# A tower kernel's router, residual and closing sums rearranged: results named by lower and higher expert, the residual in every-fourth order, turned rows and logits in one product

## The chip, the cores and the metric

The kernel runs on one core of a Trainium2 chip. The metric is the device time of one execution in microseconds. A core has five engines with their own instruction queues: TensorE (PE in the rows; PEld is its weight load), VectorE (DVE), ScalarE (ACT), GpSimd (POOL) and SyncE (SP, which here only starts transfers). They run in parallel and meet through semaphores; an instruction that waits holds up everything behind it on its own engine.

## The reference

The part that matters, shortened (8 experts, each token goes to two of them):

```
h = patches(x) @ tok_W + tok_b                    # x: 128 x 750 x 32; h: 128 x 92 x 128, 11776 tokens
h = h + attention(layernorm(h))                   # 8 heads, then a product with Wlt (1024 x 128)
t = layernorm(h)
gates = softmax(t @ Wr + br)                      # 8 gates a token
top_vals, top_idx = top_k(gates, 2);  top_vals = top_vals / top_vals.sum()
out = h + sum over the two chosen e of top_val_e * (relu(t @ W1[e] + b1[e]) @ W2[e] + b2[e])
```

## The kernel before

It works in four parts, one after the other, and everything is float32 (a product is made as three products of split halves, `three`, or as transposes and full products).

**Part one** (functions inside `steps_first`) makes the embedding and the attention for 32 groups of 4 sequences in 8 steps each. ScalarE keeps the embedding of a group as `hT` (feature by token, L830), SyncE stores it to `h_scratch` (L441), GpSimd scales the softmax (`scale_prob`, L635).

**Part two** (`steps_second`, `chunk`) goes over 23 chunks of 512 tokens. While chunk c is routed, the attention rows of chunk c+1 are turned and projected, in 8 steps j on three engines: TensorE turns 4 blocks (`turn_a`, L1573) and projects two steps later (`project`, L351 to L353, L1582); ScalarE keeps the turned block's upper half (`keep_aTh`, L924), VectorE its rest (`keep_aTl`, L1164, steps 0 to 5), and the projection of a step needs both. VectorE adds the residual to the finished projection (`keep_h1`, L1174, written as `h`). The token of the attention row order is every fourth one, so this add reads the residual `hch` with a stride of four. TensorE turns `h1` to token rows (`turn_h`, L1593) and makes the router's logits and the mean (`logits`, L1600). VectorE copies the mean (`lean`, L1180), ScalarE keeps the residual rows (`keep_res`, L950, into `h1tok`), sums squares (L931, needs `lean`), VectorE and GpSimd make the inverse root (L1185, L761), and VectorE picks the two experts in a chain of small instructions in which each waits for the one before through the semaphore `route` (`link`): `take_logits` to `chosen`, L1200 to L1230. The row addresses and weights follow one chunk later (`weigh`, L1240 to L1243; `rows_of`, L1248 to L1253). GpSimd scatters two copies of each token's row to the region of its experts (L770).

The order of an engine's work around the change is written by hand in `chunk` of each engine. On VectorE a chunk is: h; step 0: aT_l, `weigh` and `rows_of` of the chunk before; step 1: aT_l, `lean`; steps 2 to 5: aT_l (variance at step 4); then the routing chain in steps 5 to 7; then the next chunk's h. On ScalarE: aT_h at every step, behind it at step 1 the residual rows, at steps 2 and 3 the squares, at the last step the scaled rows `trow`.

**Part three** (`tiles`) runs 53 tiles of 512 rows through their expert: 8 first tiles, one for each expert, then the rest in the order of the experts, and fillers last. The inputs give 51 tiles with rows and 2 fillers; expert 7, the last, has the tiles 46 to 50 of the rest. GpSimd scatters the weighed results to `y_scratch` (L797).

**Part four** waits until the results of all real tiles have landed (L577), loads both results of every token (`load_y`, L589, 46 transfers of 256 KB), adds them to the residual (`add_first` on VectorE, L1409 and for the first six chunks L1412; `add_second` on GpSimd, L808) into six output buffers `outs`, and ScalarE sends them (`send`, L1023). The input slots hold 12 chunks, so a load waits for the sum of 12 chunks before.

Of the kernel before, what the change touches and what calls it, by code (L numbers as in the profile page):

```python
# [5 lines left out]
ALU = mybir.AluOpType  # L6
# [6 lines left out]
P = 128  # L13
# [35 lines left out]

ROWW = D + 2  # L50
# [9 lines left out]
FIN = 12  # L60
FIRST = 6
OUTS = 6
BOTH = 6
# [6 lines left out]
REST = TILES - NE  # L70
TABLE_SET = 7
# [27 lines left out]
def build(nc, x, tok_w, tok_b, wq, wk, wv, wlt, wr, br, w1, b1, w2, b2, out):  # L99
# [3 lines left out]
    y_dram = nc.dram_tensor("y_scratch", (Y_ROWS, D), F32, kind="Internal").ap()  # L103
    ax_in = ax_dram.rearrange("(b f h i) -> b f h i", f=D, h=H, i=S)
# [3 lines left out]
    with ExitStack() as ctx, nc.allow_non_contiguous_dma("biases once"):  # L108
# [3 lines left out]
        def sem(name):  # L112
# [7 lines left out]
        before = sb("before", [P, P])  # L120
        closing = ExitStack()
        ylt = sb("ylt", [P, 2, 2, RT, D], stack=closing)
# [3 lines left out]
        wlt_f = sb("wlt_f", [P, AC - HL, D])  # L126
        w1s = sb("w1s", [D, NE, W1B], F32R)
# [7 lines left out]
        wrc = sb("wrc", [D, NE + 1])  # L135
# [10 lines left out]
        unhidden = ExitStack()  # L146
        yhid = sb("yhid", [P, 2, 2, RT, D], stack=unhidden)
        unhidden.close()
# [42 lines left out]
        val = sb("val", [D, 2, GB, HH, S], stack=first)  # L191

# [14 lines left out]
        fillers = sb("fillers", [1, 2])  # L207
        real = sb("real", [1, 2], I32)
# [11 lines left out]
        lean = sb("lean", [P, RT], stack=second)  # L220
# [11 lines left out]
        top = sb("top", [P, 8, RT], stack=second)  # L232
# [36 lines left out]
        yroom = sb("yroom", [P, 4, 2, RT, D], stack=fourth)  # L269
        sb("tin_room", [P, (2 * W1B + WRING * WB + XRING * TR * ROWW) - 4 * 2 * RT * D], stack=fourth)  # L270
        outs = sb("outs", [P, OUTS, RT, D], stack=fourth)
        osb = [outs[:, s] for s in range(OUTS)]
        sb("ytok_room", [P, 2 * TR * D], stack=fourth)
        yearly = sb("yearly", [P, 4, 2, RT, D], stack=fourth)
        yin = [room[:, s] for room, n in ((yearly, 4), (ylt, 2), (yroom, 4), (yhid, 2)) for s in range(n)]
# [3 lines left out]
        bank = [ctx.enter_context(nc.psum_tensor(f"bank{i}", [P, 512], F32)) for i in range(8)]  # L279
        front_ps, score_ps, probT_ps, mix_ps, val_ps = bank[0:2], bank[2:4], bank[4:6], bank[6], bank[7]  # L280
        opening_x, opening_z = ((front_ps[1], bank[2]), (bank[4], bank[5])), (front_ps[1], bank[2], bank[3], bank[4])
        turn_ps, proj_ps, tok_ps = (bank[0], bank[1], bank[4], bank[7]), bank[2], bank[3]
        count_ps, logit_ps = bank[5], bank[6]
        lg_ps = logit_ps[:, 0:RT * (NE + 1)].rearrange("p (r e) -> p r e", r=RT)
# [12 lines left out]
        x_in = [sem("x_in0"), sem("x_in1")]  # L297
        xT_done, xT_kept, h_done, h_kept, h_out = (sem(n) for n in ("xT_done", "xT_kept", "h_done", "h_kept", "h_out"))
# [18 lines left out]
        lg_done, route, mask_kept, gap_kept, gapexp_kept, count_done, posi_kept = (sem(n) for n in (  # L317
            "lg_done", "route", "mask_kept", "gap_kept", "gapexp_kept", "count_done", "posi_kept"))
# [15 lines left out]

        y_in = [sem(f"y_in{i}") for i in range(FIN)]
        sum1_kept, sum2_kept, real_kept = sem("sum1_kept"), sem("sum2_kept"), sem("real_kept")
        out_sent = [sem(f"out_sent{i}") for i in range(OUTS)]

# [5 lines left out]
        NR = 20  # L344
# [36 lines left out]

        def chunks_of(step):

            for c in range(NCH):
                step(c, c // FIN, c % FIN)

# [40 lines left out]
        def _(sp):  # L427
# [10 lines left out]
            def store_h(g):  # L438
                at_least(sp, h_kept, g + 1)
                dst = h_dram[:, g * GT:(g + 1) * GT] if isinstance(g, int) else h_dram[:, bass.ds(g * GT, GT)]  # L440
                sp.dma_start(dst, hT[:]).then_inc(h_out, 16)  # L441

            def load_a(c, i, q):

                at_least(sp, aT_done, AC * (c - 1))
                at_least(sp, h1_kept, c - 1)
                if isinstance(c, int):
                    rows, cols = ax_rows[c * CT:(c + 1) * CT, :], h_dram[:, c * CT:(c + 1) * CT]
                else:
                    rows, cols = ax_rows[bass.ds(c * CT, CT), :], h_dram[:, bass.ds(c * CT, CT)]  # L450
                sp.dma_start(arow[q][:], rows.rearrange("(p r) n -> p r n", p=P)).then_inc(a_in[q], 16)
                sp.dma_start(hch[q][:], cols).then_inc(a_in[q], 16)
# [104 lines left out]
            def tile(n, i, q):  # L557
# [11 lines left out]
                if not isinstance(n, int) or n + 2 < TILES:  # L569
# [3 lines left out]
            sp.wait_ge(real_kept, 2)  # L573
            sent = [sp.value_load(real[0:1, half:half + 1], min_val=16 * TR * (2 * T // TT // 2),
                                  max_val=16 * TR * ((TILES + 1 - half) // 2)) for half in (0, 1)]
            for half in (0, 1):
                sp.wait_ge(y_out[half], sent[half])  # L577

            def rows(ap, c, first):
                sl = slice(first + c * CT, first + (c + 1) * CT) if isinstance(c, int) else bass.ds(c * CT + first, CT)  # L580
                return ap[sl, :].rearrange("(p r) d -> p r d", p=P)

            def load_y(c, i, q):
                at_least(sp, sum2_kept, c - FIN + 1)
                if isinstance(c, int) and c == FIRST:
                    sp.wait_ge(hid_done, FC * TILES)
                    sp.wait_ge(part_done, FC * TILES)
                for choice in (0, 1):
                    sp.dma_start(yin[q][:, choice], rows(y_dram, c, (1 - choice) * T)).then_inc(y_in[q], 16)  # L589
# [1129 lines left out]
```

## Time and profile before

| | us |
|---|---|
| median of 3 runs (1650.81 to 1654.66) | 1654.32 |
| profiled execution, its own time | 1642.94 |
| its span, first to last instruction | 1640.8 |
| part one, to about | 808 |
| part two, to about | 1170 |
| part three, to about | 1583 |
| part four, to the end | 1640.8 |

In the profiled execution TensorE is busy 88% of the span, VectorE 72%, ScalarE 62%, GpSimd 49%. These shares are means over four parts with different limits. The profiled execution is 11.4 us below the median of the runs; what lies outside its span is 2.1 us.

### The profile page before, as it was taken

The numbers are of one execution on the slowest core, as the hardware profiler recorded it, in microseconds if no ns is written. First come the engines' busy times: TensorE is split into PE (matmuls) and PEld (weight loads), VectorE is DVE, ScalarE is ACT, GpSimd is POOL, SyncE is SP. The second block draws the span as 40 slices with busy tenths as digits, with TensorE's granted clock in tenths as the row PEclk, the third lists the DMA queues.
The fourth block names the chain that finished last, engine by engine and source line by source line (L and its number), as shares of the span: only waits on it lengthen the run. The fifth ranks groups of instructions, "written<-read, shape, count | busy, mean of one in ns | idle before, by whom it ended". The sixth has DMA issues, their size and how long they took to land.

```text
span 1640.8 us, 31758 instructions
## 1 busy us (share of the span) xinstructions
PE 1446.2 (88%) x7902; PEld 1160.9 (71%) x7902; DVE 1187.4 (72%) x3088; ACT 1015.0 (62%) x2283; POOL 797.0 (49%) x887
## 2 busy tenths in 40 slices
PE   5999999999999999999898788778689989989860
PEld 4778888888888888888676666666467777767740
DVE  3998998998998998998877666656555555545553
ACT  2778878887887887887766555555444444444430
POOL 1674444443444444444246655555735555555545
PEclk9999999999999999999999899988789999999985
DMA  3323222222222122222377754545466666656568
GB/s 83 135 84 141 84 83 93 77 95 84 74 101 81 72 101 82 84 87 74 146 244 242 239 206 157 202 151 192 148 217 218 209 214 209 225 201 211 207 214 318
DMA packets 115925, 249.58 MB, mean 152 GB/s; under 512 B 15504, under 2 KB 70944, under 8 KB 112928
## 3 DMA queue, kind: packets, MB, share of 16 engines
q1 hardware_dynamic: 94640, 209.63, 36.1%
q0 software_dynamic: 14368, 32.25, 6.0%
q10 hardware_dynamic: 6864, 7.09, 1.2%
q8 instruction: 22, 0.36, 0.1%
q14 instruction: 31, 0.25, 0.0%
HBM read 100.78 MB, written 92.56 MB: 118 GB/s over the span
## 4 chain that ended last, share of the span: by engine, by line
PE 73%; issue 7%; DVE 6%; another core or an unknown queue 4%; DMA 4%; ACT 3%; POOL 2%; SPq 1%; ACTq 0%; DVEq 0%; POOLq 0%
PE bank L351 16%; PE bank L353 15%; PE bank L352 14%; PE bank L1508 9%; PE bank L1439 5%; PE bank L1533 4%; PE bank L1573 3%; PE bank L1670 1%; PE bank L1429 1%; PE bank L1582 1%; PE bank L1645 1%; ACT aT_h L924 1%; DMA yroom<-y_scratch 1%; DMA yearly<-y_scratch 1%
## 5 line engine op out<-in xcount | busy, mean ns | idle before, releaser
L635 POOL TENSOR_TENSOR prob<-expo,inv 92x368 f32<-92x368 f32 x256 | 205.0, 801 | 417.2 <-DVE inv L1123 417.2
L797 POOL DMA_INDIRECT y_scratch<-ytok,tin x212 | 206.1, 972 | 195.9 <-DVE ytok L1377 103.6
L1368 DVE SCALAR_TENSOR_TENSOR hid_l<-bank,hid_h 128x512 fp32r<-128x512 f32 x212 | 145.8, 691 | 169.9 <-ACT hid_h L986 105.6
L986 ACT ACTIVATE hid_h<-bank 128x512 fp32r<-128x512 f32 x212 | 126.3, 598 | 192.0 <-PE bank L353 162.6
L770 POOL DMA_INDIRECT sorted_scratch<-trow,posi x184 | 180.7, 982 | 113.5 <-issue 85.0
L1508 PE MATMUL bank<-z,xnT 128*92 128x368 f32 x512 | 200.1, 472 | 0.0
L1116 DVE TENSOR_REDUCE peak<-bank 92x4 f32<-92x368 f32 x256 | 136.1, 532 | 72.3 <-PE bank L1508 72.2
L846 ACT ACTIVATE z<-bank 128x368 f32<-128x368 f32 x256 | 122.1, 477 | 64.4 <-PE bank L353 56.9
L885 ACT ACTIVATE w2s<-bank 128x368 fp32r<-128x368 f32 x256 | 122.5, 479 | 45.8 <-PE bank L353 40.9
L892 ACT ACTIVATE expo<-cent 92x368 f32<-92x368 f32 x256 | 130.2, 508 | 30.6 <-DVE cent L1128 28.1
L1164 DVE TENSOR_TENSOR aT_l<-bank,aT_h 128x512 fp32r<-128x512 f32 x138 | 94.6, 690 | 70.9 <-ACT aT_h L924 62.8
L924 ACT ACTIVATE aT_h<-bank 128x512 fp32r<-128x512 f32 x138 | 82.0, 603 | 97.2 <-PE bank L1573 64.6
L1143 DVE TENSOR_TENSOR w2s<-bank,w2s 128x368 fp32r<-128x368 f32 x256 | 136.1, 532 | 5.5 <-ACT w2s L885 2.4
L1128 DVE TENSOR_TENSOR cent<-bank,peak 92x368 f32<-92x368 f32 x256 | 136.4, 533 | 1.0
L1136 DVE TENSOR_TENSOR probT_l<-bank,probT_h 92x368 fp32r<-92x368 f32 x256 | 134.9, 527 | 1.8 <-ACT probT_h L873 1.8
L1109 DVE TENSOR_REDUCE total<-expo 92x4 f32<-92x368 f32 x256 | 133.6, 522 | 0.5 <-ACT expo L892 0.3
L901 ACT ACTIVATE val<-bank 128x368 f32<-128x368 f32 x256 | 120.5, 471 | 17.0 <-PE bank L353 16.4
L1533 PE MATMUL bank<-ident,prob 92*92 92x92 f32 x1024 | 123.4, 242 | 0.2 <-POOL prob L635 0.2
L351 PE MATMUL bank<-probT_h,xtok_h 92*128 92x368 f32 x256 | 114.0, 445 | 10.3 <-DVE w2s L1143 7.5
L1573 PE MATMUL bank<-ident,arow 128*128 128x128 f32 x736 | 121.0, 291 | 1.7 <-DMA hch<-h_scratch 1.6
L1573 PEld LDWEIGHTS bank<-ident,arow 128*128 128x128 f32 x736 | 97.7, 153 | 32.8 <-issue 14.7
L873 ACT ACTIVATE probT_h<-bank 92x368 fp32r<-92x368 f32 x256 | 119.7, 468 | 0.3
(202 smaller groups left out, 3872.4 us busy)
## 6 DMA issues: line engine op xcount, KB each, us to landing
ax_scratch<-val SPq DMA_DIRECT2D x64, 736.0 KB, 3.5
arow<-ax_scratch SPq DMA_DIRECT2D x23, 2048.0 KB
w1t<-w1s SPq DMA_DIRECT2D x53, 512.0 KB
w2t<-w2s SPq DMA_DIRECT2D x53, 512.0 KB
tin<-sorted_scratch SPq DMA_DIRECT2D x53, 260.0 KB
xin<-in_x_dram SPq DMA_DIRECT2D x32, 372.0 KB
h_scratch<-hT SPq DMA_DIRECT2D x32, 184.0 KB, 7.2
hch<-h_scratch SPq DMA_DIRECT2D x23, 256.0 KB
```

The costliest lines, as they stand in the source:

```text
L351: mm(dst, wh, vh, start=start, stop=False)
L352: mm(dst, wh, vl, start=False, stop=False)
L353: return mm(dst, wl, vh, start=False, stop=stop)
L635: nc.gpsimd.tensor_tensor(prob[:, k % 2], expo[:, k % 2], inv[:, k % 2].unsqueeze(2).to_broadcast([S, HH, S]), ALU.mult).then_inc(prob_kep ...
L770: pool.indirect_dma_start(out=sorted_dram, out_offset=bass.IndirectOffsetOnAxis(ap=posi[:, q, choice, r:r + 1], axis=0), in_=trow[:, q, ch ...
L797: pool.indirect_dma_start(out=y_dram, out_offset=bass.IndirectOffsetOnAxis(ap=tin[:, b, r, D:D + 1].bitcast(I32), axis=0), in_=ytok[:, b % ...
L1116: V.tensor_reduce(peak[:, k % 2], sc, AX_X, ALU.max).then_inc(peak_kept, 1)
L1128: V.tensor_tensor(cent[:, k % 2], sc, peak[:, k % 2].unsqueeze(2).to_broadcast([S, HH, S]), ALU.subtract).then_inc(cent_kept, 1)
L1368: V.scalar_tensor_tensor(hid_l[:, f], hid_ps[f][:], 0.0, hid_h[:, f].bitcast(F32), ALU.max, ALU.subtract).then_inc(hidl_kept, 1)
L1508: mm(score_ps[k % 2][0:S, 0:GT], xnT[:, q, b * S:(b + 1) * S], z[:, b, half * HH:(half + 1) * HH, :], start=True, stop=True).then_inc(scor ...
L1533: ins = nc.tensor.transpose(probT_ps[kt % 2][0:S, m * S:(m + 1) * S], prob[:, kt % 2, m], ident[0:S, 0:S])
L1573: ins = nc.tensor.transpose(turn_ps[j % TURNS][:, r * P:(r + 1) * P], arow[q][:, r, j * P:(j + 1) * P], ident[:])
```

## The change

Four edits.

1. **Results named by lower and higher expert.** `one[:, 0]` now marks the chosen expert with the lower number and `one[:, 1]` the one with the higher; the weights are sorted into the same order. A lower result can't come from expert 7, so SyncE waits for the tiles below the last expert (`below_last`), loads all 23 lower results, then waits for all real tiles and loads the 23 higher ones. The slots now suffice for all but two loads: 12 early ones and 32 in `ywide`, which lies over the split expert weights and so waits for the last weight load.
2. **Sums in place.** Both results are added into `h1tok` itself, 16 chunks on VectorE and 7 (9, 11 to 21) on GpSimd, each engine doing both sums of its chunks.
3. **Residual in every-fourth order.** GpSimd copies `hT` to `hP` in that order in part one (`turn_round`), the store and load of the residual use it, and `keep_h1` reads without a stride. The store's runs become 368 bytes, the load's 512.
4. **Turned rows and logits in one product.** `turnw` is the identity beside the router's weights; one product of 137 columns for each 128 tokens takes the place of the transpose and the logits' product. Its result fills two banks, VectorE copies the logits and the mean together (`lgraw`), and ScalarE's `keep_res` now waits for that copy.

In the diff the first line is ScalarE's `keep_h`, and the `add_both` that is shown is GpSimd's; VectorE's is the same with its own semaphores.

```diff
-                at_least(act, h_out, 16 * g)
+                at_least(act, hp_kept, g)
...
+            def turn_round(g):
+                pool_waits((h_kept, g + 1), (h_out, 16 * g))
+                nc.gpsimd.tensor_copy(hP[:], hT[:].rearrange("d (t r) -> d r t", r=RT)).then_inc(hp_kept, 1)
...
+                if k == 1 and exists(g + 1):
+                    turn_round(g + 1)
                 if exists(g):
                     scale_prob(g, k)
...
             def keep_res(c, q):
-                at_least(act, res_done, c + 1)
+                at_least(act, lean_kept, c + 1)
...
-                V.tensor_tensor(h1[:, q].rearrange("d (r p) -> d r p", r=RT), proj_ps[:].rearrange("d (r p) -> d r p", r=RT),
-                                hch[q][:].rearrange("d (p r) -> d r p", r=RT), ALU.add).then_inc(h1_kept, 1)
+                V.tensor_tensor(h1[:, q], proj_ps[:], hch[q][:], ALU.add).then_inc(h1_kept, 1)
...
             def keep_lean(c):
-                at_least(dve, lg_done, c + 1)
+                at_least(dve, res_done, c + 1)
                 at_least(dve, square_kept, 2 * c)
-                V.tensor_copy(lean[:].unsqueeze(2), lg_ps[:, :, NE:NE + 1]).then_inc(lean_kept, 1)
+                V.tensor_copy(lgraw[:].rearrange("p (a b) e -> p a b e", a=2), hl_ps[:, :, :, D:LW]).then_inc(lean_kept, 1)
...
+            def mark_in_order(c):
+                step_no[0] += 1
+                V.tensor_tensor(top[:, 8], top[:, 4], top[:, 5], ALU.max).then_inc(route, 1)
+                link(c, V.tensor_tensor(top[:, 9], top[:, 4], top[:, 5], ALU.min))
+                link(c, V.tensor_tensor(one[:], rank[:].unsqueeze(1).to_broadcast([P, 2, RT, NE]),
+                                        top[:, 8:10].unsqueeze(3).to_broadcast([P, 2, RT, NE]), ALU.is_equal))
...
-                gate = [trow[:, q, choice, :, D + 1:D + 2] for choice in (0, 1)]
-                ratio = top[:, 3].unsqueeze(2)
+                both = [P, 2, RT]
                 mine = trow[:, q, :, :, D:D + 1].bitcast(I32)
+                step_no[0] += 2
+                V.tensor_tensor(top[:, 10], top[:, 4], top[:, 5], ALU.is_gt).then_inc(route, 1)
+                V.tensor_tensor(top[:, 11], top[:, 5], top[:, 4], ALU.is_gt).then_inc(route, 1)
                 link(c, V.tensor_scalar(top[:, 6], top[:, 3], 1.0, None, ALU.add))
-                link(c, V.reciprocal(gate[1], top[:, 6].unsqueeze(2)))
+                step_no[0] += 1
+                V.reciprocal(top[:, 7], top[:, 6]).then_inc(route, 1)
                 V.tensor_scalar(mine, mine, 2 * CT, None, ALU.add)
-                V.tensor_tensor(gate[0], gate[1], ratio, ALU.mult)
+                link(c, V.tensor_tensor(top[:, 8:10], top[:, 10:12], top[:, 3].unsqueeze(1).to_broadcast(both), ALU.max))
+                V.tensor_tensor(trow[:, q, :, :, D + 1:D + 2].rearrange("p k r o -> p k (r o)"), top[:, 8:10],
+                                top[:, 7].unsqueeze(1).to_broadcast(both), ALU.mult)
...
             def turn_h(c, q):
                 at_least(pe, h1_kept, c + 1)
                 at_least(pe, trow_kept, 2 * c)
                 at_least(pe, res_kept, c)
                 for r in range(RT):
-                    ins = nc.tensor.transpose(tok_ps[:, r * D:(r + 1) * D], h1[:, q, r * P:(r + 1) * P], ident[:])
+                    ins = mm(hl_ps[:, r // 2, r % 2], h1[:, q, r * P:(r + 1) * P], turnw[:], start=True, stop=True)
                 ins.then_inc(res_done, 1)
-
-            def logits(c, q):
-                at_least(pe, mask_kept, c)
-                for r in range(RT):
-                    ins = mm(lg_ps[:, r], h1[:, q, r * P:(r + 1) * P], wrc[:], start=True, stop=True)
-                ins.then_inc(lg_done, 1)
...
+            for half in (0, 1):
+                sp.wait_ge(y_out[half], below_last[half])
+            for c in range(NCH):
+                if c == EARLY:
...
+                load_y(c, low_in[c], T)
             for half in (0, 1):
                 sp.wait_ge(y_out[half], sent[half])
+            for c in range(NCH):
+                if c >= WIDE - (NCH - EARLY):
+                    sp.wait_ge(dve_low, c - (WIDE - (NCH - EARLY)) + 1)
+                load_y(c, high_in[c], 0)
...
+            def add_both(n, c):
+                pool_waits((res_kept, NCH), (y_in[c], 32))
+                res = h1tok[:, c * RT:(c + 1) * RT]
+                nc.gpsimd.tensor_tensor(res, res, low_in[c], ALU.add).then_inc(pool_low, 1)
+                pool.wait_ge(pool_low, n + 1)
+                nc.gpsimd.tensor_tensor(res, res, high_in[c], ALU.add).then_inc(pool_sum, 1)
```

On ScalarE in part two, the step 1 to step 2 of one chunk (`h1tok` is the residual rows of `keep_res`, `aT_h` the kept blocks of the next chunk, `square` the sums of squares). Before:

```order
L924 ACTIVATE aT_h<-bank 128x512 [waits proj_done,aT_done]
L950 ACTIVATE h1tok<-bank 128x512 [waits res_done]
L924 ACTIVATE aT_h<-bank 128x512 [waits proj_done,aT_done]
L931 ACTIVATE square,varB<-bank,lean 128x128 [waits rstd2_kept,lean_kept]
L931 ACTIVATE square,varB<-bank,lean 128x128
```

And in the changed kernel:

```order
L941 ACTIVATE aT_h<-bank 128x512 [waits proj_done,aT_done]
L967 ACTIVATE h1tok<-pair_ps 128x512 [waits lean_kept]
L941 ACTIVATE aT_h<-bank 128x512 [waits proj_done,aT_done]
L948 ACTIVATE square,varB<-pair_ps,lgraw 128x128 [waits rstd2_kept,lean_kept]
L948 ACTIVATE square,varB<-pair_ps,lgraw 128x128
```

Nothing changed places; the residual rows now wait for VectorE's copy, and the aT_h of step 2 stands behind them.

On VectorE in part two, from the end of a chunk's routing chain over the next h to the weights (`top` holds small results of four values a row, `one` the marks, `h` is `keep_h1`). Before:

```order
L1214 TENSOR_REDUCE top<-key 128x4 [waits route]
L1215 TENSOR_TENSOR one<-rank,top 128x32 [waits route]
L1223 TENSOR_TENSOR mask_line<-one 128x32 [waits route]
L1224 TENSOR_TENSOR top<-top 128x4
L1230 TENSOR_REDUCE upto<-mask_line 128x32 [waits route]
L1174 TENSOR_TENSOR h<-bank,hch 128x512 [waits a_in1,proj_done]
L1164 TENSOR_TENSOR aT_l<-bank,aT_h 128x512 [waits proj_done,aTh_kept]
L1240 TENSOR_SCALAR top<-top 128x4 [waits goal_kept,gapexp_kept]
L1241 RECIPROCAL trow<-top 128x4 [waits route]
L1242 TENSOR_SCALAR trow<-trow 128x8 [waits route]
L1243 TENSOR_TENSOR trow<-trow,top 128x4
```

And in the changed kernel, first the end of the chain, then the weights:

```order
L1240 TENSOR_TENSOR top<-top 128x4 [waits route]
L1241 TENSOR_TENSOR top<-top 128x4
L1242 TENSOR_TENSOR one<-rank,top 128x64 [waits route]
L1251 TENSOR_TENSOR mask_line<-one 128x32 [waits route]
```

```order
L1268 TENSOR_TENSOR top<-top 128x4 [waits goal_kept,gapexp_kept]
L1269 TENSOR_TENSOR top<-top 128x4
L1270 TENSOR_SCALAR top<-top 128x4
L1272 RECIPROCAL top<-top 128x4 [waits route]
L1273 TENSOR_SCALAR trow<-trow 128x8
L1274 TENSOR_TENSOR top<-top 128x8
L1275 TENSOR_TENSOR trow<-top 128x8 [waits route]
```

Two small instructions came in ahead of h, where the mark of the second expert has given way to a mark of both, and three in `weigh` behind it.

On SyncE at the end of part three (`w1t` is the last tile's weights, `yearly`, `ylt`, `ywide` the slots of the results). Before:

```order
L517 DMA w1t<-w1s 128x1024
L589 DMA yearly<-y_scratch 128x512 [waits y_out1,y_out0]
L589 DMA ylt<-y_scratch 128x512 x4
L589 DMA yroom<-y_scratch 128x512 [waits part_done,hid_done]
L589 DMA yearly<-y_scratch 128x512 [waits sum2_kept]
```

And in the changed kernel:

```order
L520 DMA w1t<-w1s 128x1024
L582 DMA yearly<-y_scratch 128x512 [waits y_out1,y_out0]
L582 DMA ylt<-y_scratch 128x512 x4
L582 DMA ywide<-y_scratch 128x512 [waits w2_in1,w2_in0,w2_in2,w1_in1,w1_in0]
L582 DMA ywide<-y_scratch 128x512 [waits y_out1,y_out0]
L582 DMA yearly<-y_scratch 128x512 [waits dve_low] x2
```

The wait for all real tiles has moved behind 23 loads, and the first wait on `y_out` is now the one for the tiles below expert 7.

## Rows read from the trace of the kernel before

**Rows 1.** Busy time by engine, parts two and four (windows); last columns: granted clock, DMA share, GB/s

```profile
808.00:1170.00 362.00, 298.54 (x1618) 231.37 (x1618) 235.67 (x809) 202.78 (x521) 200.42 (x216) 0.92 0.56 195
1583.00:1641.00 58.00, 2.58 (x12) 1.34 (x10) 24.51 (x31) 0.89 (x2) 29.75 (x25) 0.54 0.86 321
```

**Rows 2.** Waits in part two: us in total, times, longest

```profile
DVE aT_l L1164 <- ACT aT_h L924: 60.5, 66, 3.7
PE bank L351 <- DVE aT_l L1164: 35.7, 20, 4.5
DVE h L1174 <- remote: 11.7, 4, 3.0
ACT square L931 <- DVE lean L1180: 7.2, 7, 1.7
```

**Rows 3.** VectorE's timeline over chunk 1: start, duration, line

```profile
845.72 1.08 DVE L1174 TENSOR_TENSOR h<-bank,hch 128x512 f32<-128x512 f32 x1
...
848.92 0.69 DVE L1164 TENSOR_TENSOR aT_l<-bank,aT_h 128x512 fp32r<-128x512 f32 x1
849.53 0.15 DVE L1180 COPY lean<-bank 128x4 f32<-128x4 f32 x1
849.60 0.68 DVE L1164 TENSOR_TENSOR aT_l<-bank,aT_h 128x512 fp32r<-128x512 f32 x1
...
853.54 0.21 DVE L1200 SCALAR_TENSOR_TENSOR shift<-lean,rstdB 128x4 f32<-128x4 f32 x1
...
856.35 0.19 DVE L1215 TENSOR_TENSOR one<-rank,top 128x32 f32<-128x32 f32 x1
856.57 0.19 DVE L1223 TENSOR_TENSOR mask_line<-one 128x32 fp32r<-128x32 f32 x1
...
857.09 1.09 DVE L1174 TENSOR_TENSOR h<-bank,hch 128x512 f32<-128x512 f32 x1
```

**Rows 4.** ScalarE's timeline over the same chunk

```profile
847.60 0.60 ACT L950 ACTIVATE h1tok<-bank 128x512 f32<-128x512 f32 x1
848.84 0.60 ACT L924 ACTIVATE aT_h<-bank 128x512 fp32r<-128x512 f32 x1 [0.64 <-PE bank L1573]
849.71 0.37 ACT L931 ACTIVATE square<-bank,lean 128x128 f32<-128x128 f32 x1 [0.28 <-DVE lean L1180]
```

**Rows 5.** TensorE's timeline over the same chunk

```profile
846.86 0.66 PE L1593 MATMUL bank<-ident,h 128*128 128x128 f32 x4
847.35 0.96 PE L1600 MATMUL bank<-wrc,h 128*128 128x9 f32 x8
848.16 0.64 PE L1573 MATMUL bank<-ident,arow 128*128 128x128 f32 x4
...
855.07 1.88 PE L1582 MATMUL bank<-aT_f,wlt_f 128*128 128x512 f32 x4
```

**Rows 6.** GpSimd's timeline in part one, one step's scaling

```profile
455.85 0.80 POOL L635 TENSOR_TENSOR prob<-expo,inv 92x368 f32<-92x368 f32 x1 [2.50 <-DVE inv L1123]
```

**Rows 7.** Groups by line: GpSimd's casts of part one (busy us, mean ns | idle)

```profile
L654 POOL CAST xtok_h<-xtok 92x512 fp32r<-92x512 f32 x32 | 19.5, 611 | 0.2 <-POOL xtok L649 0.2
```

**Rows 8.** SyncE's timeline at the end of part three

```profile
1569.78 0.49 SPq L517 DMA_DIRECT2D w1t<-w1s  x1
1583.28 3.73 SPq L589 DMA_DIRECT2D yearly<-y_scratch  x8
```

**Rows 9.** Sums of part four on VectorE and GpSimd, timeline

```profile
1587.83 0.69 DVE L1412 TENSOR_TENSOR outs<-outs,yearly 128x512 f32<-128x512 f32 x1
...
1602.45 1.26 POOL L808 TENSOR_TENSOR outs<-outs,yroom 128x512 f32<-128x512 f32 x1 [0.64 <-DVE outs L1409]
...
1603.03 1.23 DVE L1409 TENSOR_TENSOR outs<-yroom,h1tok 128x512 f32<-128x512 f32 x1 [0.66 <-DMA yroom<-y_scratch]
...
1631.03 1.26 POOL L808 TENSOR_TENSOR outs<-outs,yhid 128x512 f32<-128x512 f32 x1 [0.68 <-DVE outs L1409]
```

**Rows 10.** Ten microseconds of part four (windows, columns as in rows 1)

```profile
1610.00:1620.00 10.00, 0.00 (x0) 0.00 (x0) 4.53 (x5) 0.00 (x0) 6.84 (x6) 0.50 1.05 405
```

More of the change, by code:

```diff
@@ L59 @@
 Y_ROWS = 2 * T + (NE + SPARE) * TT
[L60 to L63, printed above, removed]
+EARLY = 12
+WIDE = 32
+BY_POOL = tuple(range(9, 23, 2))
 MOST = T // TT
@@ L70 @@
 REST = TILES - NE
+BY_DVE = tuple(c for c in range(NCH) if c not in BY_POOL)
 TABLE_SET = 7
@@ L126, in build @@
         wlt_f = sb("wlt_f", [P, AC - HL, D])
+        last = ExitStack()
+        ywide = sb("ywide", [P, WIDE, RT, D], stack=last)
+        last.close()
         w1s = sb("w1s", [D, NE, W1B], F32R)
@@ L219, in build @@
         sb("behind_tiles", [P, 1072], stack=second)
-        lean = sb("lean", [P, RT], stack=second)
+        lgraw = sb("lgraw", [P, RT, NE + 1], stack=second)
+        lean = lgraw[:, :, NE]
         varB = sb("varB", [P, RT], stack=second)
@@ L231, in build @@
         place = sb("place", [P, RT, NE], stack=second)
-        top = sb("top", [P, 8, RT], stack=second)
+        top = sb("top", [P, 12, RT], stack=second)
         base = sb("base", [P, NE], stack=second)
@@ L572, in _ @@
             tiles(sp, tile)
-            sp.wait_ge(real_kept, 2)
-            sent = [sp.value_load(real[0:1, half:half + 1], min_val=16 * TR * (2 * T // TT // 2),
-                                  max_val=16 * TR * ((TILES + 1 - half) // 2)) for half in (0, 1)]
+            sp.wait_ge(real_kept, 4)
+            most = [16 * TR * ((TILES + 1 - half) // 2) for half in (0, 1)]
+            below_last, sent = ([sp.value_load(real[0:1, k, half:half + 1], min_val=16 * TR * (NE // 2), max_val=most[half])
+                                 for half in (0, 1)] for k in (0, 1))
@@ new lines, in load_y @@
+            def load_y(c, slot, first):
+                sp.dma_start(slot, y_dram[first + c * CT:first + (c + 1) * CT, :].rearrange("(p r) d -> p r d", p=P)
+                             ).then_inc(y_in[c], 16)
+            for half in (0, 1):
+                sp.wait_ge(y_out[half], below_last[half])
+            for c in range(NCH):
+                if c == EARLY:
+                    for k in (0, 1):
+                        sp.wait_ge(w1_in[k], 16 * ((TILES - k + 1) // 2))
+                    for k in range(WRING):
+                        sp.wait_ge(w2_in[k], 16 * ((TILES - k + WRING - 1) // WRING))
+                load_y(c, low_in[c], T)
@@ L576, in _ @@
             for half in (0, 1):
                 sp.wait_ge(y_out[half], sent[half])
[L579 to L589, printed above, removed]
```

154 lines of the change are left out of this document (77 added, 77 removed).

## The prediction

> **What bounds the kernel now.** I read the page first and cut the span where its engines change, into the four parts of the table above. Part one isn't moved by more than a copy, part three not at all; parts two and four are. The view by windows [rows 1] shows what differs there. In part two (362 us for 23 chunks) no engine is full: TensorE 298.5 us, VectorE 235.7, ScalarE 202.8. In part four TensorE is done and DMA takes 0.86 of its engines' time.
>
> In part two I went to the waits [rows 2] and the timelines of an undisturbed chunk. The reader should see a ring: TensorE's projection waits for aT_l (35.7 us in all), aT_l waits for ScalarE's aT_h (60.5 us). In chunk 1 VectorE itself has next to no gap: h at 845.72, the routing chain from 853.54, the next h at 857.09, 11.37 us later [rows 3]. On average a chunk takes 362/23 = 15.7 us; the rest is waits that the profile puts on "remote" (11.7 us before h alone), waits between the engines, and stretches in which the granted clock falls to the lower of its levels, 1.2 GHz, since the mean is 0.92 of 2.4 GHz [rows 1, 2]. In part four I read the sums and the DMA rate: 405 GB/s with the engines full [rows 10].
>
> **Part one: the copy and the store.** GpSimd gets 32 copies of 128x368. The trace has no strided copy on this engine; its plain cast of 92x512 takes 0.61 us [rows 7], so 0.44 us by elements is the low end. VectorE's strided h takes 1.08 us where the plain aT_l of the same shape takes 0.69 [rows 3], a factor of 1.57, which makes 0.69 us the high end. The copy stands ahead of step 1's scaling, where GpSimd idles 2.50 us waiting for VectorE [rows 6]; if hT is written within that time, 0.69 of it is free, and I take 0. If hT came so late that a third of the copy, some 0.25 us, stood out, that would come 32 times: 8 us is the upper bound. SyncE's store waits for the copy, with a whole group's time until the next copy wants the buffer back: 0.
>
> **Part two, VectorE.** h loses its stride: 1.08 to 0.69, -0.39 us. `weigh` gets three instructions more. A linked one costs 0.22 us from start to start (L1215 to L1223), an unlinked one 0.07 (lean to aT_l) [rows 3]; two of the comparisons and a regrouped link make +0.24. The end of the chain swaps one linked instruction of 32 elements for an unlinked and a linked one of 4 and a linked one of 64: +0.32. Per chunk the sum is +0.17 us, 0.15 less than the chain's growth, because the lean copy comes 0.15 us earlier after h than before.
>
> **Part two, ScalarE: the wait that moved.** This is the largest term. Before, the residual rows start 1.88 us after h (847.60), aT_h of step 2 at 3.12 (848.84), and both are done when lean arrives at 3.81; the squares follow it [rows 3, 4]. Now the residual rows wait for lean, and behind them stand aT_h of step 2, then the squares, then the aT_h of steps 3 to 7. In the new chunk lean starts at 3.81 - 0.15 = 3.66 and is done by 3.85; the residual rows start at 3.9, aT_h of step 2 half a microsecond later at 4.4, done at 5.0; so VectorE's aT_l of step 2 starts at 5.05, not 3.88 (849.60). That is 1.2 us late. VectorE waits there with an empty hand, and behind aT_l stand the other blocks, the variance, the whole routing chain and the next h; TensorE's projection of step 2 and the steps after it wait for that aT_l.
>
> How often does it count? In 7 chunks ScalarE already waited for lean with everything ahead of it done, 1.0 us on average (7.2 us) [rows 2]: there I charge all of it, 7 x 1.2 = 8.4 us. In the other 15 that have a chunk behind them ScalarE came to the squares after lean, because a "remote" wait or a block turned late had held it, or TensorE ran at its lower clock and ended last; some of the 1.2 is absorbed, I take a quarter, 4.5 us. Sum 13 us; bounds 0 and 22 x 1.2 = 26. The chain's 0.32 us is full where the next h follows the chain and nothing where another wait ends last: bounds 0 and 7, I take half, 3.5.
>
> **Part two, TensorE.** Four transposes and eight logit instructions took 847.35 - 846.86 = 0.49 and 848.16 - 847.35 = 0.81 us from start to start [rows 5]. The new product is not in the trace. It is a full product like the logits', eight instructions, two for each 128 tokens. The nearest full product with many columns, four instructions of 512, takes 1.88 us [rows 5]; by columns that is 8 x 0.47 x 137/512 = 1.0 us. If all of the logits' 0.81 were weight loads that nothing hides, it would be 1.8. The row of 512 columns has its loads in it and shows no gap, so I take 1.05, a gain of 0.25; the other end, 0.5 us more a chunk, is 11 us and lies in the last rival. But TensorE waits for aT_l afterwards, so in the sum it is 0; with h's 0.39 it would be worth 0.64 us a chunk if TensorE's own chain from h ended last (a rival). Part two: **+16.5 us**.
>
> **Part four.** SyncE issues its last weight load at 1569.78 and today's first result load at 1583.28 [rows 8]; the results below expert 7 are there long before (its tiles 46 to 50 come last), so 23 loads move up by up to 13 us. Traffic is the same: 46 loads and 23 stores of 256 KB, 18.1 MB, 45 us at 405 GB/s [rows 10]. If traffic were all, the end would come about 13 us earlier.
>
> It isn't all. Every chunk still needs two sums, and none starts before the higher result is in, at about 1589 to 1590, against 1587 today. Alone a sum takes 0.69 us on VectorE and 1.26 on GpSimd. But VectorE's sum that starts at 1603.03, inside GpSimd's of 1602.45 to 1603.71, takes 1.23: it ends 0.55 us after GpSimd does, so it stood still until then [rows 9]. Sums of the two engines don't overlap. The new split is 32 on VectorE and 14 on GpSimd: 32 x 0.69 + 14 x 1.26 = 39.7 us in a row, less up to 0.14 for each of VectorE's that comes straight behind one of GpSimd's, some 38.5. From 1590 the last sum ends at 1628.5; today it ends at 1631.03 + 1.26 = 1632.3. I take **-4 us** with the store behind it a little faster in a quieter queue; bounds 0 and -14.
>
> The Trainium skill ("SBUF — State Buffer", section "Who interferes with whom") says the same more widely: a VectorE instruction with two SBUF inputs and a GpSimd instruction that reads SBUF take one shared port by an exclusive lock, and the one that starts second stands still for the whole of the first. The trace agrees for VectorE behind GpSimd (1.23 against 0.69); it has no sum of GpSimd behind one of VectorE. By that rule GpSimd's would stretch too, and the sum stays at 39.7 us.
>
> **Sum.** 0 + 13 + 3.5 + 0 - 4 = +12.5 us. The profiled execution would go from 1642.94 to 1655.4. The median of the runs is 11.4 us above it; I add the same to it: 1654.3 + 12.5 = **1667**.
>
> **Rivals.**
> *TensorE's chain ends the chunk (the other side).* If what closes a chunk is h, the turned rows and the projection in a row, the aT_l delay is hidden and each chunk gains 0.64 us: 22 x 0.64 = 14, and with part four 18: 1636. For it: TensorE is the busiest engine of part two, and its clock falls there. Against: in chunk 1 the next h follows the routing chain, not the projection. It turns on one number: a mean chunk below 15.7 us.
> *Part four is bound by traffic.* If the sums fit beside each other, the end is 14 us earlier: +16.5 - 14 = +2.5, 1657, no change to be measured. For it: today's DMA is full. Against: the 1.23 us.
> *The waits absorb most of it.* With part two at +5, the sum is +1: 1655.
> *The delay counts in full.* 26 + 7 - 4 = +29: 1683; a product of 1.8 us that nothing covers goes the same way.
>
> **Chances.** Forecast 0.50; TensorE's chain 0.18; traffic 0.12; absorbed 0.10; in full 0.10. A measurement of this kernel can tell about 0.3%, 5 us. The forecast and "in full" are slower (0.60). TensorE's chain is faster (0.18), and so is a third of the traffic case, where part two costs less than I say (0.04). The rest, 0.18, is the same. The forecast's own range is 1660 to 1676; the range of 8 in 10 runs from 1642, which leaves out most of the TensorE case, to 1684.
>
> **What would show it.** In part two: the residual rows beginning right after the copy of the logits, 3.9 us after h; aT_l of step 2 about 5 us after h, with an idle time that ends on aT_h; a mean chunk of 16.4 us; the product near 1.05 us. In part four: the first result load at about 1571, the last sum at about 1628 of today's clock, VectorE's sums of 1.2 us beside GpSimd's. In part one: no change. I am wrong if ScalarE's residual rows wait and yet aT_l isn't late at the end of the chunk, or if the two engines' sums run side by side.

## The result, and the profile after

The changed kernel takes 1.0049 of the time before, with a 95% interval of 1.0029 to 1.0069 over 38 runs of each, side by side. On the median of before in that series, 1647.75 us, that is 8.1 us slower, 4.8 to 11.4. The median of the changed kernel is 1653.13 us; the two medians alone differ by 5.4 us, near the low end of that interval. Forecast were 12.5 us more on 1654.32, that is 1667: the sign held and the size was too large. The 1653.13 us lie below the forecast's own range of 1660 to 1676, and inside the wide one of 1642 to 1684. About half of the distance to 1667 is the base, which was 6.6 us above the median of the longer series. The profiled execution took 1645.93 us with a span of 1644.0.

Parts two and four of the changed kernel, with the columns of [rows 1]; both windows follow the parts, which lie later than before:

```profile
808.00:1184.00 376.00, 297.60 (x1516) 225.16 (x1516) 236.29 (x917) 202.19 (x526) 200.44 (x217) 0.90 0.56 189
1594.00:1644.00 50.00, 2.30 (x10) 1.10 (x9) 36.24 (x34) 0.69 (x1) 29.92 (x22) 0.57 0.82 309
```

The engines do no more work in part two than before; they wait more. The waits of part two, as in [rows 2]:

```profile
DVE aT_l L1184 <- ACT aT_h L941: 69.4, 82, 2.9
PE bank L358 <- DVE aT_l L1184: 62.0, 42, 4.3
ACT h1tok L967 <- DVE lgraw L1199: 47.2, 22, 4.6
```

The third is new, in 22 chunks, and TensorE's wait for aT_l has grown from 35.7 to 62.0 us. Chunk 1 on VectorE, to be laid beside [rows 3]:

```profile
847.18 0.68 DVE L1194 TENSOR_TENSOR h<-bank,hch 128x512 f32<-128x512 f32 x1
...
850.31 0.69 DVE L1184 TENSOR_TENSOR aT_l<-bank,aT_h 128x512 fp32r<-128x512 f32 x1
850.92 0.18 DVE L1199 COPY lgraw<-pair_ps 128x36 f32<-128x36 f32 x1
852.25 0.69 DVE L1184 TENSOR_TENSOR aT_l<-bank,aT_h 128x512 fp32r<-128x512 f32 x1 [1.15 <-ACT aT_h L941]
...
855.83 0.15 DVE L1219 SCALAR_TENSOR_TENSOR shift<-lgraw,rstdB 128x4 f32<-128x4 f32 x1
...
859.62 0.68 DVE L1194 TENSOR_TENSOR h<-bank,hch 128x512 f32<-128x512 f32 x1
```

The same chunk on ScalarE, as in [rows 4]:

```profile
851.14 0.60 ACT L967 ACTIVATE h1tok<-pair_ps 128x512 f32<-128x512 f32 x1 [2.23 <-DVE lgraw L1199]
851.63 0.59 ACT L941 ACTIVATE aT_h<-bank 128x512 fp32r<-128x512 f32 x1
```

The rows start 3.96 us after h, aT_l of step 2 follows at 5.07 behind an idle 1.15 us, and the next h comes after 12.44 us instead of 11.37. TensorE's product of 137 columns, to [rows 5], and GpSimd's copy in its timeline and its group, to [rows 6, 7]:

```profile
848.05 1.10 PE L1628 MATMUL pair_ps<-turnw,h 128*128 128x137 f32 x8
```

```profile
455.14 0.84 POOL L670 COPY hP<-hT 128x368 f32<-128x368 f32 x1
457.73 0.80 POOL L642 TENSOR_TENSOR prob<-expo,inv 92x368 f32<-92x368 f32 x1 [1.75 <-DVE inv L1143]
```

```profile
L670 POOL COPY hP<-hT 128x368 f32<-128x368 f32 x32 | 27.0, 844 | 15.7 <-ACT hT L847 15.7
```

The copy takes 0.84 us, more than either bound, and GpSimd still idles 1.75 us before the next scaling. Part four on SyncE, as in [rows 8]; the whole part lies 10.6 us later than before (GpSimd's last scatter ends at 1604.12, before at 1593.51):

```profile
1579.20 0.49 SPq L520 DMA_DIRECT2D w1t<-w1s  x1
1582.92 3.71 SPq L582 DMA_DIRECT2D yearly<-y_scratch  x8
1586.68 2.65 SPq L582 DMA_DIRECT2D ylt<-y_scratch  x4
1589.51 22.98 SPq L582 DMA_DIRECT2D ywide<-y_scratch  x32
```

The sums on VectorE and GpSimd, as in [rows 9], and a stretch behind the loads, as in [rows 10]:

```profile
1605.35 0.69 DVE L1443 TENSOR_TENSOR h1tok<-h1tok,yearly 128x512 f32<-128x512 f32 x1 [6.79 <-issue]
...
1612.71 1.73 DVE L1445 TENSOR_TENSOR h1tok<-h1tok,ywide 128x512 f32<-128x512 f32 x1
...
1636.14 0.69 DVE L1445 TENSOR_TENSOR h1tok<-h1tok,ywide 128x512 f32<-128x512 f32 x1
...
1640.12 0.69 DVE L1445 TENSOR_TENSOR h1tok<-h1tok,yearly 128x512 f32<-128x512 f32 x1
```

```profile
1612.63 1.26 POOL L822 TENSOR_TENSOR h1tok<-h1tok,ylt 128x512 f32<-128x512 f32 x1 [8.51 <-issue]
1613.96 1.59 POOL L824 TENSOR_TENSOR h1tok<-h1tok,ywide 128x512 f32<-128x512 f32 x1
```

```profile
1620.00:1630.00 10.00, 0.00 (x0) 0.00 (x0) 9.90 (x7) 0.00 (x0) 9.76 (x7) 0.50 0.57 215
```

Measured from the end of the last scatter, the loads start 21.2 us ahead of it (before 10.2), but the first sum comes 1.2 us behind it (before 6.4 ahead): the first higher result stands behind 23 lower ones in the same queue. From 1612.6 on each sum of one engine stretches the other's, until GpSimd is done and VectorE's take 0.69 us again (1636.14). From 1620 on the DMA share is down to 0.57, so the loads no longer hold the sums back.

The program doesn't end with a sum or a store. GpSimd closes with an instruction called DRAIN, and it is long. Here it is in the kernel before and in the changed one (duration in ns three times, then start in us), with GpSimd's last sum of the changed kernel between them; the last sum of before is in [rows 9]:

```profile
L108 POOLq DRAIN  x1: 9560/9560/9560, 1631.0 to 1631.0; - x1
```

```profile
1633.97 1.59 POOL L824 TENSOR_TENSOR h1tok<-h1tok,yearly 128x512 f32<-128x512 f32 x1
```

```profile
L110 POOLq DRAIN  x1: 9887/9887/9887, 1633.9 to 1633.9; - x1
```

In both, GpSimd's last sum ends (1632.29 and 1635.56), the DRAIN ends 8.3 us later (1640.55 and 1643.82), and the span ends 0.2 us after that. In the kernel before, no engine worked and no DMA moved anything meanwhile; this is the window from 1634 to the end, with the columns of [rows 1]:

```profile
1634.00:1640.70 6.70, 0.00 (x0) 0.00 (x0) 0.00 (x0) 0.00 (x0) 0.00 (x0) 0.50 0.00 0
```

### The profile page after: what moved, and what is told of

Its sections match the earlier page's. It is cut to its first block, busy times and chain, and to the rows that moved or that the text cites. A ratio compares the mean times of both kernels' runs of the same rounds, so it can differ in the third digit from the quotient of the medians.

```text
span 1644.0 us, 31777 instructions
## 1 busy us (share of the span) xinstructions
PE 1443.3 (88%) x7810; PEld 1151.3 (70%) x7810; DVE 1201.5 (73%) x3211; ACT 1013.5 (62%) x2283; POOL 822.0 (50%) x916
## 4 chain that ended last, share of the span: by engine, by line
PE 75%; DVE 10%; issue 7%; ACT 3%; another core or an unknown queue 3%; POOL 1%; DMA 1%; ACTq 0%; DVEq 0%; POOLq 0%
PE bank L358 15%; PE bank L360 13%; PE bank L359 13%; PE pair_ps L1542 9%; PE bank L1473 5%; PE bank L1567 4%; PE bank L1607 4%; PE pair_ps L360 2%; PE bank L1616 2%; PE pair_ps L359 1%; PE pair_ps L358 1%; ACT aT_h L941 1%; PE bank L1463 1%; PE bank L1697 1%
## 5 line engine op out<-in xcount | busy, mean ns | idle before, releaser
L1542 PE MATMUL pair_ps<-z,xnT 128*92 128x368 f32 x512 | 200.1, 472 | 0.0
L1136 DVE TENSOR_REDUCE peak<-pair_ps 92x4 f32<-92x368 f32 x256 | 136.0, 531 | 71.2 <-PE pair_ps L1542 70.9
L902 ACT ACTIVATE w2s<-bank 128x368 fp32r<-128x368 f32 x256 | 122.5, 478 | 47.3 <-PE bank L360 42.9
L1003 ACT ACTIVATE hid_h<-bank 128x512 fp32r<-128x512 f32 x106 | 62.9, 598 | 137.1 <-PE bank L360 110.0
L1406 DVE SCALAR_TENSOR_TENSOR hid_l<-pair_ps,hid_h 128x512 fp32r<-128x512 f32 x106 | 73.2, 691 | 88.0 <-ACT hid_h L1003 45.7
L1148 DVE TENSOR_TENSOR cent<-pair_ps,peak 92x368 f32<-92x368 f32 x256 | 136.5, 533 | 1.1
L1406 DVE SCALAR_TENSOR_TENSOR hid_l<-bank,hid_h 128x512 fp32r<-128x512 f32 x106 | 72.6, 689 | 85.0 <-ACT hid_h L1003 54.0
L358 PE MATMUL bank<-aT_h,wlt_h 128*128 128x512 f32 x138 | 75.1, 544 | 65.1 <-DVE aT_l L1184 62.0
```

What stands on the lines that cost most here:

```text
L358: mm(dst, wh, vh, start=start, stop=False)
L1148: V.tensor_tensor(cent[:, k % 2], sc, peak[:, k % 2].unsqueeze(2).to_broadcast([S, HH, S]), ALU.subtract).then_inc(cent_kept, 1)
L1406: V.scalar_tensor_tensor(hid_l[:, f], hid_ps[f][:], 0.0, hid_h[:, f].bitcast(F32), ALU.max, ALU.subtract).then_inc(hidl_kept, 1)
L1542: mm(score_ps[k % 2][0:S, 0:GT], xnT[:, q, b * S:(b + 1) * S], z[:, b, half * HH:(half + 1) * HH, :], start=True, stop=True).then_inc(scor ...
```

## The experiments

Part two is told by the time from the first h to the last; by how many of its 22 chunks took less than 13.7 us; part four by the time from the end of GpSimd's last scatter to the end of the span. These three are from one profile each. The four series are: the changed kernel; e1 to e4; e0, e7, e8 and e9; e5, e10, e11 and e12. The last three were run on three different chips.

| kernel | ratio to before | interval | first to last h | short chunks | part four |
|---|---|---|---|---|---|
| before | 1 | | 331.6 | 9 | 47.3 |
| e11: before again | | | 337.7 | 7 | 46.8 |
| changed | 1.0049 | 1.0029 to 1.0069 | 342.6 | 5 | 39.9 |
| e0: changed again | 1.0039 | 1.0000 to 1.0077 | 347.6 | 4 | 41.2 |
| e1: rows before copy | 0.9989 | 0.9959 to 1.0020 | 338.4 | 9 | 40.3 |
| e4: copy early | 0.9996 | 0.9959 to 1.0033 | 341.4 | 10 | 41.1 |
| e12: before, with the wait | 1.0040 | 1.0006 to 1.0073 | 350.0 | 5 | 47.4 |
| e3: strided residual | 1.0010 | 0.9978 to 1.0042 | 342.8 | 4 | 38.5 |
| e8: load in pieces | 1.0079 | 1.0037 to 1.0120 | 341.8 | 3 | 40.3 |
| e9: pieces, rows before copy | 1.0013 | 0.9977 to 1.0049 | 329.4 | 6 | 38.5 |
| e2: sums on VectorE | 1.0003 | 0.9968 to 1.0038 | 350.5 | 3 | 34.4 |
| e5: loads late | 1.0082 | 1.0044 to 1.0121 | 353.2 | 2 | 49.3 |
| e7: pairs | 0.9972 | 0.9936 to 1.0008 | 328.6 | 7 | 37.3 |
| e10: rows before copy, sums on VectorE | 0.9950 | 0.9919 to 0.9982 | 343.2 | 8 | 35.3 |

The medians of before in the four series were 1647.75, 1664.94, 1640.65 and 1667.25 us, so a ratio is always to before in its own series. Part three, which no kernel here changes, took 427.4 us in the first profile of before and 447.7 in the second (last h to last scatter); spans therefore don't tell the kernels apart.

**e1 and e4: what does the rows' wait cost?** e1 turns one order round:

```diff
             def keep_res(c, q):
-                at_least(act, lean_kept, c + 1)
+                at_least(act, res_done, c + 1)
...
             def keep_lean(c):
-                at_least(dve, res_done, c + 1)
+                at_least(dve, res_kept, c + 1)
```

> The changed kernel with one order turned round: ScalarE's residual rows wait for the product alone, and VectorE's copy of logits and mean waits for the rows. Theory W (ScalarE's rows stand idle behind VectorE's copy and hold up aT_h, aT_l and the end of the chunk): rows start about 2 us after h instead of 3.96, an undisturbed chunk falls from 12.4 to about 11.8 us, part two loses 6 to 9 of the 11 us that it gained, ratio to the kernel before about 1.000. Rival C (the longer chain of small VectorE operations and the merged product are what costs): the undisturbed chunk stays at 12.2 or more and the ratio near 1.005.

e4 keeps the order and brings the copy forward:

```diff
                         weigh(c - 1, 1 - q)
+                        keep_lean(c)
                         rows_of(c - 1, 1 - q)
...
-                    if j == 1:
+                    if j == 0 and not after_first:
                         keep_lean(c)
```

> The changed kernel with VectorE's copy of logits and mean moved ahead of the row addresses (rows_of), which frees ScalarE's rows some 1.5 us earlier without changing which waits for which. Theory W: the rows start 2.4 to 2.6 us after h, the undisturbed chunk falls to 11.7 to 12.0, ratio 0.999 to 1.002. Rival C: no change, 1.005. Where the product is late, VectorE now stands still in front of the addresses; if that matters more than the rows, the ratio rises above 1.006.

Both came out as theory W has it: 0.9989 and 0.9996. The interval of e4 overlaps a little with the changed kernel's, and the changed kernel was not run in this series. VectorE in chunk 1 of e1:

```profile
848.72 0.68 DVE L1194 TENSOR_TENSOR h<-bank,hch 128x512 f32<-128x512 f32 x1
...
852.54 0.68 DVE L1184 TENSOR_TENSOR aT_l<-bank,aT_h 128x512 fp32r<-128x512 f32 x1
...
860.32 0.68 DVE L1194 TENSOR_TENSOR h<-bank,hch 128x512 f32<-128x512 f32 x1
```

And ScalarE:

```profile
850.73 0.60 ACT L967 ACTIVATE h1tok<-pair_ps 128x512 f32<-128x512 f32 x1 [0.30 <-PE pair_ps L1628]
```

The rows start 2.01 us after h, aT_l of step 2 at 3.82, and the chunk takes 11.60 us. e4's takes 11.64. The longer routing chain, the new product and the shorter h are still in both, so together they cost 0.2 to 0.3 us of an undisturbed chunk (11.37 before), and the wait costs 0.8 (12.44 less 11.60).

The same series has a second measure of the wait: e2 below keeps it, and differs from e1 otherwise only in part four, which is 5.9 us shorter (34.4 and 40.3). Yet e2's ratio is the higher one, 1.0003 against 0.9989, which is 2.3 us. So the wait costs about 8 us of the kernel's time.

**e12 and e11: the wait alone, in the kernel before.**

```diff
             def keep_res(c, q):
-                at_least(act, res_done, c + 1)
+                at_least(act, lean_kept, c + 1)
```

> The kernel before with one edit alone: ScalarE's residual rows wait for VectorE's copy of the mean (lean) and not for the turned rows. Theory W: rows start about 4 us after h, an undisturbed chunk goes from 11.4 to about 12.5 us, ratio 1.005 to 1.009 (8 to 15 us), nearly all that part two lost. Rival C (the chain and the product): the ratio stays within 0.998 to 1.002.

> The kernel before, unchanged, for a second profile: its part two (first h to last h) took 331.6 us in the first one. If one profile is a fair sample, 326 to 337 us; part four 46 to 48 us behind the last scatter.

VectorE in chunk 1 of e12:

```profile
846.33 1.09 DVE L1174 TENSOR_TENSOR h<-bank,hch 128x512 f32<-128x512 f32 x1
...
851.43 0.69 DVE L1164 TENSOR_TENSOR aT_l<-bank,aT_h 128x512 fp32r<-128x512 f32 x1 [1.15 <-ACT aT_h L924]
...
858.51 1.09 DVE L1174 TENSOR_TENSOR h<-bank,hch 128x512 f32<-128x512 f32 x1
```

One line makes the chunk 12.18 us instead of 11.37, and the kernel 0.4% slower (0.06 to 0.73): 6.7 us on 1667.25, a little under what was expected. The second profile of before lies just above its expected 326 to 337 us in part two, and 6 us above the first one, so a single profile of part two is good to some 6 us.

**e0, e8 and e9: do long chunks absorb the delay behind the big load?** In about every other chunk an engine stands still for 2 to 5 us with nothing to wait for that the profile names. e8 cuts the load that starts then; the waits for the load are counted anew to match:

```diff
-                sp.dma_start(arow[q][:], rows.rearrange("(p r) n -> p r n", p=P)).then_inc(a_in[q], 16)
+                for r, step_of in enumerate((0, 2, 3, 5)):
+                    if r and not (isinstance(c, int) and c < 2):
+                        sp.wait_ge(aT_done, AC * (c - 1) + step_of)
+                    sp.dma_start(arow[q][:, r], rows.rearrange("(p r) n -> p r n", p=P)[:, r]).then_inc(a_in[q], 16)
...
```

> The changed kernel as it is, beside the next three on one chip, as their measure. If the first ratio, 1.0049, holds on any chip: 1.003 to 1.007. If chips differ in how much of the delay other waits absorb: 0.999 to 1.003.

> The changed kernel with the 2 MB load of a chunk's attention rows cut into four of 512 KB, started behind h and behind steps 2, 3 and 5 of the turning. Theory A (in about every other chunk ScalarE or VectorE stands still for 2 to 5 us with nothing to wait for, right behind the start of this load, and that stall absorbs the delay of the residual rows): the stalls shrink, long chunks fall from 18 to 14 us or less, part two loses 15 to 40 us, ratio 0.98 to 0.995. Rival B (the stall has nothing to do with the load): chunks as before, 1.002 to 1.006, or slower where TensorE waits for the last piece.

e9 is e8 with the order of e1.

> Rows before copy (residual rows wait for the product alone, the copy for the rows) and the load in four pieces, both. Theory A: with the stall gone the rows' delay is no longer absorbed, so the turned order is now worth most of 0.8 us in each of 22 chunks: 10 to 18 us less than with the pieces alone (ratio lower by 0.006 to 0.011). If other waits absorb it, the two kernels with pieces differ by less than 0.003.

Theory A fell: e8 is no faster than e0 (1.0079 against 1.0039, overlapping). Chunk 2 of e8 on SyncE, and VectorE's copy in it:

```profile
859.68 0.33 SPq L457 DMA_DIRECT2D arow<-ax_scratch  x1
...
860.71 6.75 SPq L457 DMA_DIRECT2D arow<-ax_scratch  x3
```

```profile
866.61 0.20 DVE L1203 COPY lgraw<-pair_ps 128x36 f32<-128x36 f32 x1 [3.81 <-remote]
```

The issues of the four pieces are spread over 7.8 us and VectorE stands still for 3.81 us all the same. What causes the stall stays open. e9 against e8 gives the order of rows and copy once more, in one series: 0.66% less, 11 us on 1640.65. That is the size that theory A named for e9, but the stalls that were to be gone for it are still there.

**e3: the residual's order.** The store and load of `h_scratch` take the plain order again, `turn_round` goes, and h reads with the stride (the diff's lines on `hP` and `keep_h1` undone).

> The changed kernel with the residual stored in its plain order again: no copy on GpSimd in part one, and h reads with the stride of four. If h stands in the chain that ends a chunk, as the prediction had it, h goes from 0.69 to about 1.08 us and up to 22 x 0.39 = 8.6 us come back, less where another wait ends a chunk: ratio 1.007 to 1.010. Part one stays as it is (32 copies of 0.84 us were hidden). Rival: TensorE or waits end most chunks, or the copies in part one did cost something: the ratio stays within 1.003 to 1.006, and part one is shorter by up to 27 us x the share that stood out.

1.0010 with an interval of 0.9978 to 1.0042 is not above the changed kernel's, and lies below both ranges that were expected; chunk 1 takes 12.69 us instead of 12.44. The 0.39 us that h saves shows in an undisturbed chunk, by two thirds, and not in the kernel's time. Part one was no shorter: the first h came at 837.08, with the copies at 836.26 and 836.61. What the order brings in all is not settled by these runs.

**e2: all sums on VectorE.**

```diff
-BY_POOL = tuple(range(9, 23, 2))
+BY_POOL = ()
```

> The changed kernel with all 46 sums of part four on VectorE and none on GpSimd. Theory L (sums of the two engines shut each other out, so GpSimd's 14 cost more there than on VectorE): 46 x 0.67 = 31 us from the first sum on instead of 35.5, the end comes 4 to 5 us earlier, ratio about 1.002. Rival S (the engines work side by side and GpSimd takes load off): VectorE alone needs 9 us more than its own 32 sums, the end is no earlier or later, ratio 1.005 or more. Rival T (traffic ends part four): no change, 1.005.

The first and the last of VectorE's 46 sums in e2:

```profile
1639.86 0.69 DVE L1443 TENSOR_TENSOR h1tok<-h1tok,yearly 128x512 f32<-128x512 f32 x1 [6.80 <-DMA ywide<-y_scratch]
...
1669.81 0.69 DVE L1445 TENSOR_TENSOR h1tok<-h1tok,yearly 128x512 f32<-128x512 f32 x1
```

46 sums take 30.6 us, 0.67 each, where the two engines needed 35.5; part four takes 34.4 us instead of 40 to 41. Theory L is right. A little of the gain, some 0.6 us, is that GpSimd's DRAIN is over long before the end: in e2, e7 and e10 the span ends 0.4 us after the last store has landed, and in the changed kernel that store landed at 1643.01, in a span of 1644.05.

**e5: loads late.** SyncE's first wait is for `sent`, not `below_last`.

> The changed kernel with the early loads undone: all 46 loads of results wait for all real tiles, so they start some 8 us ahead of the last scatter's end instead of 20. If the early start is what part four gained: first sum 9 us behind the last scatter instead of 2, part four 45 to 48 us instead of 40, ratio 1.008 to 1.010. If the sums in place (no pairs through output buffers) gained it: part four stays at 40 to 41.

VectorE's first sum in e5:

```profile
1644.86 0.69 DVE L1443 TENSOR_TENSOR h1tok<-h1tok,yearly 128x512 f32<-128x512 f32 x1 [16.37 <-DMA ywide<-y_scratch]
```

It comes 10.6 us behind the last scatter, and part four takes 49.3 us, longer than expected and longer than before the change. So the early start is worth 9 us, and without it the rest of the change to part four costs 2; that this is the new order of loads, all lower ones first, is not shown apart from the rest.

**e7: pairs.** The order of e1, sums on VectorE, and behind the wait for `sent` the other 11 lower loads each beside its higher one.

> Rows before copy, all sums on VectorE, and in part four 12 early loads, then the higher results in pairs with the lower ones that are left. Part four: the first sum comes when the first higher result lands, about 5 us sooner than behind 23 lower ones, and 46 sums of 0.67 us follow each other: the end comes 8 to 10 us sooner than in the changed kernel, 0.5 to 0.6% less than it, and up to 0.5% more from the rows in part two. If traffic bounds part four, only 3 us.

SyncE's loads in e7, and one of VectorE's later sums:

```profile
1582.12 2.01 SPq L582 DMA_DIRECT2D ylt<-y_scratch  x4
1590.94 25.69 SPq L582 DMA_DIRECT2D ywide<-y_scratch  x31
```

```profile
1614.60 0.69 DVE L1444 TENSOR_TENSOR h1tok<-h1tok,ywide 128x512 f32<-128x512 f32 x1 [1.17 <-DMA ywide<-y_scratch]
```

The first sum comes 3.6 us ahead of the last scatter, as expected, but SyncE issues no load from 1584 to 1591, the loads finish later, and from 1611 on the sums wait for them. Part four is 37.3 us, 2 to 3 more than with e2's order and 3 to 4 less than in the changed kernel, not the 8 to 10 expected: here the rival, traffic, was right.

**e10: the two corrections together**, e1 and e2.

> The changed kernel with rows before copy in part two and all 46 sums on VectorE in part four, in the changed kernel's own order of loads. If both corrections add up: part four 34.4 us behind the last scatter instead of 40 (47.3 before), part two 8 to 13 us shorter than in the changed kernel, together 14 to 19 us: ratio to the kernel before 0.989 to 0.996. If the longer routing chain and the merged product cost more than the 3.5 us of the prediction, the ratio stays at 0.998 or above.

0.9950, 0.9919 to 0.9982: faster than before by 8.3 us on 1667.25, and its interval lies below the two of the changed kernel. Part four gives about 12 of that (35.3 us against 46.8 and 47.4), so the rest of the change costs some 4 us.

## Why the prediction was right in direction and wrong in size

**The wait that moved: right, a little too large.** Rows at 3.96 us after h (3.9 forecast), aT_l of step 2 at 5.07 (5.05), an idle time that ends on aT_h. The 13 us came out as 7 to 11: 6.7 by e12, about 8 by e2 against e1, 11 by e9 against e8, each within one series. The profiles of part two give 10 to 12 in three series (e2 less e1, e12 less e11, e8 less e9, e5 less e10), and 19 for e0 less e7, each profile good to some 6 us. One reason for the smaller size is in chunk 1: aT_l of step 2 is 1.2 us late there, as forecast, but the next h comes only 0.8 us later for it (12.44 against 11.60 in the new code, 12.18 against 11.37 in the old), and the 7 chunks had been charged with 1.2. Over 22 chunks 0.8 would be 18 us, so other waits absorb part of it, as forecast; how much in which chunk is not shown.

**The chain, the product and h: about right.** With the wait taken out and part four's gain set aside, e10 leaves 4 us and e1 about 5 (1.8 us under before, with a part four that is 6.9 shorter), where 3.5 was taken. The product took 1.10 us (1.05 taken). A mean chunk took (1178.86 - 836.26)/22 = 15.6 us, not the 16.4 that was named, which was counted from the part's 362 us and so held its start as well; between the h's the mean before was already 15.1.

**Part four: the term that was mis-sized, -4 us.** Before, from the last scatter: 47.3, 46.8 and 47.4 (e12); in the seven profiles with the changed part four 38.5 to 41.2, 40.0 in the mean: 7.2 us less. The step that failed is "From 1590 the last sum ends at 1628.5; today it ends at 1631.03 + 1.26 = 1632.3. I take **-4 us** with the store behind it a little faster in a quieter queue". It took the last sum of either engine, and a store behind it, for the end. What the runs showed in its place is that the end follows GpSimd's last sum: in all eleven profiles in which GpSimd adds in part four, its DRAIN ends 8.26 us after that sum and the span 0.23 us later. In the first profiles that sum moved from 38.8 to 31.4 us behind the last scatter, 7.3 us, and the end moved with it. The new split lets GpSimd finish 5.3 us before VectorE, and the DRAIN, which stood alone at the end before, now runs beside VectorE's last sums and the stores.

In the prediction's own terms, the sums' end moved from 38.8 to 36.7 us behind the last scatter, 2.1 us and not the 3.8 forecast: they begin 5 us later than "at about 1589 to 1590" (1605.35 less the shift of 10.6), and take 35.5 us instead of 38.5. What follows the last sum fell from 8.5 to 3.2 us, and that had been given 0.2. It isn't the stores: in the kernel before the last one landed 2.0 us after its issue, at 1634.33, and 6.4 us before the end of the span. Nor is it the early start: in e5, which has none, the tail is 3.2 us too, since GpSimd is done 5.3 us ahead of VectorE there as well; where it was only 3.9 us ahead (e3), the tail was 4.6. What GpSimd does in these 8.3 us stays open.

**The sum.** By the parts, 7 to 11 + 4 to 5 - 7.2 = 4 to 9 us; 8.1 by the ratio, 5.4 by the medians, 12.5 forecast. Part four is 3.2 us of the miss, and the wait 2 to 6. The rest of the miss against 1667 is the base of three runs.

**The rivals.** TensorE's chain didn't end the chunks: with the wait taken out (e1) the kernel is level with before and not 1% under it. The delay neither counted in full (+29) nor vanished in other waits. Traffic didn't bound part four as changed (DMA share 0.57 from 1620 on), but it does in e7. The shared port of the Trainium skill ("SBUF — State Buffer", "Who interferes with whom") is borne out in part, on the side that the trace of before could not show: GpSimd's sum goes from 1.26 to 1.59 us and more beside VectorE's, and VectorE's from 0.69 to 1.73. It isn't the full sum of both, though: 14 of each took 1636.14 - 1612.71 = 23.4 us, 1.67 a pair and not 1.95. So the sums of the two engines overlap by about 0.3 us a pair, where the forecast's 38.5 us had them follow each other almost wholly.

## What to carry to other kernels

When two results move into one tile, look at who reads it: two readers that were independent now wait for each other, and which of them goes first is a choice; the one with the engine's next critical work behind it goes first. Count the tail behind the last instruction as a term of its own, and look for the engine that makes it: here it was GpSimd's closing DRAIN, 8.3 us behind its last sum, which costs nothing once GpSimd finishes that much earlier than the others. And before work is spread over a second engine, sum the two engines' times as they run side by side: 28 sums shared by both took 23.4 us here, and on VectorE alone they would take 28 x 0.67 = 18.8.

## What was not expected of the hardware

GpSimd's closing DRAIN ended 8.26 us after its last sum in eleven profiles, whatever the change, and set the end of the span in all of them; VectorE's took 0.73 us. The stalls of 2 to 5 us in about every other chunk, with nothing named that they wait for, do not depend on the 2 MB load being one transfer: with four pieces VectorE still stood still for 3.81 us. GpSimd's copy that reads every fourth element took 0.84 us for 368 elements a partition where a plain cast of 512 takes 0.61 [rows 7], 1.9 times as long for an element.
